# Loading x through GpSimd as bf16 into a ring of eight slots

## The chip, the cores and the metric

The kernel runs on one core of a Trainium2 chip. The metric is the device time of one execution in microseconds. The three runs of the kernel before took 132.04, 132.13 and 132.27 us, median 132.13.

## What is computed

For a matrix x of 1024 samples by 12500 fields (int32, here zeros and ones) and W of 12500 by 16 (float32):

```
m = (x0 > 0).astype(W.dtype)          # 1024 x 12500
s = m @ W                             # 1024 x 16
q = m @ jnp.sum(W * W, axis=-1)       # 1024
y = 0.5 * (jnp.sum(s * s, axis=-1) - q)
```

## The kernel before, in words

x comes transposed, as xT with 12500 rows of 1024 samples. The first 12416 rows are 97 chunks of 128 rows, one row per partition, laid out so that the chunks of one partition lie next to one another in memory; four chunks (a group) are 16 KB in a row for each partition, 2048 KB in all. 84 rows are left over.

Five engines work beside one another, tied by semaphores.

- SyncE (`block.sync`, L99 to L130) issues the loads: W (L101), the 84 left-over rows into `x_edge` (L102), and four groups into the four slots of `x_ring` (int32, L104). In a loop (L111), and then once more behind it (L117), it waits until the masks of a slot have been made and issues the next group into that slot. The last group is issued in three pieces (L121), and the 97th chunk, into `x_edge` again, in three parts of the batch: 512, 256 and 256 samples (L125). In the end it stores the result (L129).
- ScalarE issues one small load: the 84 left-over rows of W (L136).
- GpSimd sets the last block of W to zero (L140), waits for W and squares it (L142, `w_sq`).
- VectorE first prepares the weights, `wq_parts`: W in three bf16 parts (L154 to L160), and minus a half of the row sums of the squares (L163 to L173), again in three. `make_mask` (L176) then compares with zero, into bf16: the left-over rows, then chunk by chunk out of `x_ring` as each group lands (`x_loaded`) and as TensorE has used the masks of that slot (`group_used`, L197). At the end it adds up the three parts (L212), squares (L218) and sums (L222).
- TensorE (L229) multiplies for each chunk the eight 128x128 blocks of its mask, as stationary operand, with 51 columns of weights, and adds up over all chunks in eight banks of PSUM.

`masks` has as many slots as `x_ring`, so at most 16 chunks of either kind are held. The orders of each engine stand in the order in which they are written; there is no other scheduling.

Of the kernel before, what the change touches and what calls it, by code (L numbers as in the profile page):

```python
# [19 lines left out]
BF16 = mybir.dt.bfloat16  # L20
I32 = mybir.dt.int32

P = 128
GROUP = 4
SLOTS = 4
ROUND = GROUP * SLOTS
PARTS = 3


def build(nc: bass.Bass, xT: bass.AP, W: bass.AP, out: bass.AP):  # L30

    FIELDS, BATCH = xT.shape
# [3 lines left out]
    CHUNKS = FIELDS // P  # L36
    REST = FIELDS - CHUNKS * P
    WHOLE = CHUNKS * P
    ROUNDS = CHUNKS // ROUND
    LAST_ROUND = (ROUNDS - 1) * ROUND  # L40
    assert CHUNKS == ROUNDS * ROUND + 1 and ROUNDS >= 3 and 0 < REST < P and BATCH % P == 0

    x_rows = xT[0:WHOLE, :].rearrange("(p c) b -> p c b", c=CHUNKS)
# [3 lines left out]
    PIECES = [(0, 2), (2, 1), (3, 1)]  # L47


    BATCH_PARTS = [(0, TILES // 2), (TILES // 2, TILES // 4), (TILES * 3 // 4, TILES // 4)]  # L50

    with ExitStack() as ctx:
        def sb(name, shape, dt):
            return ctx.enter_context(nc.sbuf_tensor(name, shape, dt))

        def sem(name):
            return ctx.enter_context(nc.semaphore(name))

        x_ring = sb("x_ring", [P, SLOTS, GROUP, BATCH], I32)
        x_edge = sb("x_edge", [P, BATCH], I32)  # L60
        masks = sb("masks", [P, SLOTS, GROUP, BATCH], BF16)
        mask_rest = sb("mask_rest", [P, BATCH], BF16)
        w = sb("w", [P, CHUNKS + 1, FACTORS], F32)
# [13 lines left out]
        w_squared = sem("w_squared")  # L77
        x_loaded = [sem(f"x_loaded{s}") for s in range(SLOTS)]
        piece_loaded = [sem(f"piece_loaded{n}") for n in range(len(PIECES))]
        rest_loaded = sem("rest_loaded")  # L80
        last_loaded = [sem(f"last_loaded{n}") for n in range(len(BATCH_PARTS))]
        prep_done = sem("prep_done")
        mask_ready = sem("mask_ready")
# [8 lines left out]
        def masks_up_to(chunk):  # L92

            return chunk + 2
# [2 lines left out]

        @block.sync
        def _(sp):  # L99

            sp.dma_start(w[:, 0:CHUNKS, :], w_rows).then_inc(w_loaded, 16)  # L101
            sp.dma_start(x_edge[0:REST, :], xT[WHOLE:FIELDS, :]).then_inc(rest_loaded, 16)  # L102
            for s in range(SLOTS):
                sp.dma_start(x_ring[:, s, :, :],  # L104
                             x_rows[:, s * GROUP:(s + 1) * GROUP, :]).then_inc(x_loaded[s], 16)

            with sp.Fori(ROUND, LAST_ROUND, ROUND) as first:
                for s in range(SLOTS):

                    sp.wait_ge(mask_ready, first + (masks_up_to((s + 1) * GROUP - 1) - ROUND))  # L110
                    sp.dma_start(x_ring[:, s, :, :],  # L111
                                 x_rows[:, bass.ds(first + s * GROUP, GROUP), :]).then_inc(x_loaded[s], 16)

            for s in range(SLOTS - 1):
                sp.wait_ge(mask_ready, masks_up_to(LAST_ROUND - ROUND + (s + 1) * GROUP - 1))
                c = LAST_ROUND + s * GROUP
                sp.dma_start(x_ring[:, s, :, :], x_rows[:, c:c + GROUP, :]).then_inc(x_loaded[s], 16)  # L117
            sp.wait_ge(mask_ready, masks_up_to(LAST_ROUND - 1))
            for n, (a, k) in enumerate(PIECES):
                c = LAST_ROUND + (SLOTS - 1) * GROUP + a  # L120
                sp.dma_start(x_ring[:, SLOTS - 1, a:a + k, :],  # L121
                             x_rows[:, c:c + k, :]).then_inc(piece_loaded[n], 16)

            for n, (j, k) in enumerate(BATCH_PARTS):
                sp.dma_start(x_edge[:, j * P:(j + k) * P],  # L125
                             x_rows[:, CHUNKS - 1, j * P:(j + k) * P]).then_inc(last_loaded[n], 16)

            sp.wait_ge(close_done, CLOSE_STEPS)
            sp.dma_start(out, y[:, :]).then_inc(out_stored, 16)  # L129
            sp.wait_ge(out_stored, 16)  # L130
# [6 lines left out]

        @block.gpsimd
        def _(pool):
            nc.gpsimd.memset(w[:, CHUNKS, :], 0.0).then_inc(w_zeroed, 1)  # L140
            pool.wait_ge(w_loaded, 32)
            nc.gpsimd.tensor_tensor(w_sq[:, :, :], w[:, :, :], w[:, :, :], ALU.mult).then_inc(w_squared, 1)  # L142

        @block.vector
        def _(dve):
# [132 lines left out]
```

## Time and profile before

| | |
|---|---|
| Median of 3 runs | 132.13 us |
| Profiled execution: span | 130.3 us |
| TensorE matmul busy | 51.7 us (40%) |
| VectorE busy | 74.1 us (57%) |
| GpSimd busy | 3.9 us (3%) |
| HBM read | 52.00 MB, 399 GB/s over the span |

The profile is of one execution, and its span is the time between its first and its last recorded work; the runs are timed from outside, which is why they are longer. The digits of the 40 slices are tenths of busy time. "SPq" is the queue of SyncE, on which transfers are issued; the time of such an issue is not the time of the transfer. A busy DMA engine means one that has packets under way.

### The profile page before, as it was taken

To read this page: it belongs to the slowest core of one execution; us is meant where nothing else is said; L and a number is where in the kernel's file an instruction comes from. 1 tells how busy PE (TensorE), PEld (TensorE's weight loads), DVE (VectorE), ACT (ScalarE), POOL (GpSimd) and SP (SyncE) were. 2 spreads that over 40 slices of the span, in tenths; PEclk is the share of its full clock that TensorE was granted. 3 is DMA by queue.
4 is the path that set the end of the run, shared out by engine and by line. 5 is a ranking of instruction groups with operands and counts; after the bars stand their busy time and mean duration, and the time that the engine had idled before them with its cause. 6 is when DMAs were issued, how large, how long until landed. Compare 5 with 4: busy or idle time off the path is not lost.

```text
span 130.3 us, 2013 instructions
## 1 busy us (share of the span) xinstructions
PE 51.7 (40%) x784; PEld 38.4 (29%) x784; DVE 74.1 (57%) x115; POOL 3.9 (3%) x6
## 2 busy tenths in 40 slices
PE   0000038860623623623623624623624624624671
PEld 0000036640422422422422412422413412412450
DVE  0399999770752752752752752752742752742984
POOL 0280000000000000000000000000000000000000
DMA  4999999999999999999999999999999999999930
GB/s 111 387 428 408 448 433 408 438 443 397 433 443 413 433 443 413 433 438 418 433 438 418 418 448 423 413 443 428 418 443 428 413 443 433 413 430 408 391 142 1
DMA packets 4663, 52.05 MB, mean 400 GB/s; under 512 B 736, under 2 KB 992, under 8 KB 1588
## 3 DMA queue, kind: packets, MB, share of 16 engines
q1 hardware_dynamic: 4562, 52.00, 95.2%
q8 instruction: 2, 0.03, 0.1%
q10 hardware_dynamic: 98, 0.01, 0.1%
q14 instruction: 1, 0.01, 0.0%
HBM read 52.00 MB, written 0.00 MB: 399 GB/s over the span
## 4 chain that ended last, share of the span: by engine, by line
DMA 83%; DVE 10%; SPq 3%; issue 2%; DVEq 0%
DMA x_ring<-xT_dram 83%; DVE masks L176 9%; SPq L104 1%; SPq L121 1%; DVE sums L212 1%; DVEq L188 0%; SPq L102 0%; SPq L101 0%; DVE sums L218 0%; SPq L111 0%; DVE y L222 0%; DVEq L197 0%
## 5 line engine op out<-in xcount | busy, mean ns | idle before, releaser
L176 DVE TENSOR_SCALAR masks<-x_ring 128x1024 bf16<-128x1024 int32 x96 | 59.9, 688 | 48.4 <-DMA x_ring<-xT_dram 48.4
L229 PE MATMUL acc<-wq_parts,masks 128*128 (+1 forms) x776 | 51.2, 222 | 57.6 <-DVE masks L176 52.0
L229 PEld LDWEIGHTS acc<-wq_parts,masks 128*128 128x128 bf16 x776 | 38.0, 119 | 70.8 <-issue 59.0
L229 PE MATMUL acc<-wq_parts,mask_rest 84*128 84x51 bf16 x8 | 0.5, 220 | 18.1 <-DVE mask_rest L176 18.1
L229 PEld LDWEIGHTS acc<-wq_parts,mask_rest 84*128 84x128 bf16 x8 | 0.4, 117 | 18.1 <-DVE wq_parts L173 18.1
L156 DVE TENSOR_TENSOR w_left<-w,wq_parts 128x1568 f32<-128x1568 f32 x1 | 4.3, 4266 | 0.0
L154 DVE CAST wq_parts<-w 128x1568 bf16<-128x1568 f32 x1 | 1.0, 979 | 5.5 <-DMA w<-W_dram 5.5
L142 POOL TENSOR_TENSOR w_sq<-w 128x1568 f32<-128x1568 f32 x1 | 3.6, 3587 | 4.7 <-DMA w<-W_dram 4.7
L160 DVE TENSOR_TENSOR wq_parts<-w_left,wq_parts 128x1568 bf16<-128x1568 f32 x1 | 1.8, 1794 | 0.0
L163 DVE TENSOR_REDUCE q<-w_sq 128x98 f32<-128x1568 f32 x1 | 1.8, 1777 | 0.0
L158 DVE CAST wq_parts<-w_left 128x1568 bf16<-128x1568 f32 x1 | 1.0, 978 | 0.0
L176 DVE TENSOR_SCALAR masks<-x_edge 128x256 bf16<-128x256 int32 (+1 forms) x3 | 0.9, 335 | 0.0
L176 DVE TENSOR_SCALAR mask_rest<-x_edge 84x1024 bf16<-84x1024 int32 x1 | 0.8, 848 | 0.0
L212 DVE TENSOR_REDUCE sums<-acc 128x34 f32<-128x102 f32 (+1 forms) x3 | 0.7, 292 | 0.0
L173 DVE TENSOR_TENSOR wq_parts<-q_left,wq_parts 128x98 bf16<-128x98 f32 x1 | 0.6, 605 | 0.0
L171 DVE CAST wq_parts<-q_left 128x98 bf16<-128x98 f32 x1 | 0.4, 386 | 0.0
L167 DVE CAST wq_parts<-q_half 128x98 bf16<-128x98 f32 x1 | 0.4, 384 | 0.0
L169 DVE TENSOR_TENSOR q_left<-q_half,wq_parts 128x98 f32<-128x98 f32 x1 | 0.4, 356 | 0.0
L222 DVE TENSOR_REDUCE y<-sums 128x8 f32<-128x136 f32 x1 | 0.3, 294 | 0.0
L218 DVE SCALAR_TENSOR_TENSOR sums<-sums 128x128 f32<-128x128 f32 x1 | 0.3, 292 | 0.0
L165 DVE TENSOR_SCALAR q_half<-q 128x98 f32<-128x98 f32 x1 | 0.2, 211 | 0.0
L140 POOL MEMSET w<- 128x16 f32 x1 | 0.1, 112 | 0.3 <-POOLq L270 0.3
(4 smaller groups left out, 0.4 us busy)
## 6 DMA issues: line engine op xcount, KB each, us to landing
x_ring<-xT_dram SPq DMA_DIRECT2D x23, 2048.0 KB, 16.8
x_ring<-xT_dram SPq DMA_DIRECT2D x1, 1024.0 KB, 14.6
x_ring<-xT_dram SPq DMA_DIRECT2D x2, 512.0 KB, 15.9
w<-W_dram SPq DMA_DIRECT2D x1, 776.0 KB
x_edge<-xT_dram SPq DMA_DIRECT2D x1, 336.0 KB
x_edge<-xT_dram SPq DMA_DIRECT2D x1, 256.0 KB, 16.5
x_edge<-xT_dram SPq DMA_DIRECT2D x2, 128.0 KB, 16.3
w<-W_dram ACTq DMA_DIRECT2D x1, 5.2 KB
```

The source lines that it names most:

```text
L104: sp.dma_start(x_ring[:, s, :, :], x_rows[:, s * GROUP:(s + 1) * GROUP, :]).then_inc(x_loaded[s], 16)
L121: sp.dma_start(x_ring[:, SLOTS - 1, a:a + k, :], x_rows[:, c:c + k, :]).then_inc(piece_loaded[n], 16)
L142: nc.gpsimd.tensor_tensor(w_sq[:, :, :], w[:, :, :], w[:, :, :], ALU.mult).then_inc(w_squared, 1)
L154: nc.vector.tensor_copy(w_part(0), w[:, :, :]).then_inc(prep_done, 1)
L156: nc.vector.tensor_tensor(w_left[:, :, :], w[:, :, :], w_part(0), ALU.subtract).then_inc(prep_done, 1)
L158: nc.vector.tensor_copy(w_part(1), w_left[:, :, :]).then_inc(prep_done, 1)
L160: nc.vector.tensor_tensor(w_part(2), w_left[:, :, :], w_part(1), ALU.subtract).then_inc(prep_done, 1)
L163: nc.vector.tensor_reduce(q[:, :], w_sq[:, :, :], AX_X, ALU.add).then_inc(prep_done, 1)
L173: nc.vector.tensor_tensor(q_part(2), q_left[:, :], q_part(1), ALU.subtract).then_inc(prep_done, 1)
L176: nc.vector.tensor_scalar(dst, src, 0.0, None, ALU.is_gt).then_inc(mask_ready, 1)
L212: nc.vector.tensor_reduce(sums[:, j:j + k, :], acc[:, j:j + k, 0:PARTS * COLS].rearrange("p j (t f) -> p j f t", t=PARTS), AX_X, ALU.add). ...
L229: last = nc.tensor.matmul(acc[:, j, 0:PARTS * COLS], mask[:, j * P:(j + 1) * P], weights, start=start, stop=stop, skip_group_check=True)
```

## The change

All loads of x are issued from GpSimd rather than SyncE. `x_ring` and `x_edge` are bf16, so each of these transfers converts from int32 on its way. SLOTS goes from 4 to 8, for `x_ring` and for `masks`; ROUND is then 32 chunks, and the loop of the reloads has one turn. On GpSimd's queue the first nine loads stand between the memset and the square of W, the later ones behind it. The mask operations are the same, with a bf16 input. SyncE keeps the load of W and the store.

```diff
-SLOTS = 4
+SLOTS = 8
...
-        x_ring = sb("x_ring", [P, SLOTS, GROUP, BATCH], I32)
-        x_edge = sb("x_edge", [P, BATCH], I32)
+        x_ring = sb("x_ring", [P, SLOTS, GROUP, BATCH], BF16)
+        x_edge = sb("x_edge", [P, BATCH], BF16)
...
         @block.sync
         def _(sp):
-
             sp.dma_start(w[:, 0:CHUNKS, :], w_rows).then_inc(w_loaded, 16)
-            sp.dma_start(x_edge[0:REST, :], xT[WHOLE:FIELDS, :]).then_inc(rest_loaded, 16)
-            for s in range(SLOTS):
-                sp.dma_start(x_ring[:, s, :, :],
-                             x_rows[:, s * GROUP:(s + 1) * GROUP, :]).then_inc(x_loaded[s], 16)
...
             sp.wait_ge(close_done, CLOSE_STEPS)
             sp.dma_start(out, y[:, :]).then_inc(out_stored, 16)
...
         @block.gpsimd
         def _(pool):
+
             nc.gpsimd.memset(w[:, CHUNKS, :], 0.0).then_inc(w_zeroed, 1)
+            pool.dma_start(x_edge[0:REST, :], xT[WHOLE:FIELDS, :]).then_inc(rest_loaded, 16)
+            for s in range(SLOTS):
+                pool.dma_start(x_ring[:, s, :, :],
+                             x_rows[:, s * GROUP:(s + 1) * GROUP, :]).then_inc(x_loaded[s], 16)
+
+
             pool.wait_ge(w_loaded, 32)
             nc.gpsimd.tensor_tensor(w_sq[:, :, :], w[:, :, :], w[:, :, :], ALU.mult).then_inc(w_squared, 1)
+
+            with pool.Fori(ROUND, LAST_ROUND, ROUND) as first:
+                for s in range(SLOTS):
+
+                    pool.wait_ge(mask_ready, first + (masks_up_to((s + 1) * GROUP - 1) - ROUND))
+                    pool.dma_start(x_ring[:, s, :, :],
+                                 x_rows[:, bass.ds(first + s * GROUP, GROUP), :]).then_inc(x_loaded[s], 16)
+
+            for s in range(SLOTS - 1):
+                pool.wait_ge(mask_ready, masks_up_to(LAST_ROUND - ROUND + (s + 1) * GROUP - 1))
+                c = LAST_ROUND + s * GROUP
+                pool.dma_start(x_ring[:, s, :, :], x_rows[:, c:c + GROUP, :]).then_inc(x_loaded[s], 16)
+            pool.wait_ge(mask_ready, masks_up_to(LAST_ROUND - 1))
+            for n, (a, k) in enumerate(PIECES):
+                c = LAST_ROUND + (SLOTS - 1) * GROUP + a
+                pool.dma_start(x_ring[:, SLOTS - 1, a:a + k, :],
+                             x_rows[:, c:c + k, :]).then_inc(piece_loaded[n], 16)
+
+            for n, (j, k) in enumerate(BATCH_PARTS):
+                pool.dma_start(x_edge[:, j * P:(j + k) * P],
+                             x_rows[:, CHUNKS - 1, j * P:(j + k) * P]).then_inc(last_loaded[n], 16)
```

The lines taken out of SyncE's part behind its first loads are the same as those added on GpSimd, with `sp` for `pool`.

## Rows read from the trace of the kernel before

**Rows 1.** The page: busy shares, and the DMA line of the 40 slices.
```profile
PE 51.7 (40%) x784; PEld 38.4 (29%) x784; DVE 74.1 (57%) x115; POOL 3.9 (3%) x6
...
DMA  4999999999999999999999999999999999999930
```

**Rows 2.** The chain that ended last: by line, and its last load (start, us).
```profile
DMA x_ring<-xT_dram 83%; DVE masks L176 9%; SPq L104 1%; SPq L121 1%; DVE sums L212 1%; DVEq L188 0%; SPq L102 0%; SPq L101 0%; DVE sums L218 0%; SPq L111 0%; DVE y L222 0%; DVEq L197 0%
...
109.15 16.32 DMA x_ring<-xT_dram
```

**Rows 3.** The waits: who waited for whom, us in total, times, longest us.
```profile
PE acc L229 <- DVE masks L176: 52.0, 22, 3.9
DVE masks L176 <- DMA x_ring<-xT_dram: 48.4, 21, 3.7
```

**Rows 4.** The table by stretches: engines' busy us, PEclk, DMA share, GB/s.
```profile
2.00:3.00 1.00, 0.00 (x0) 0.00 (x0) 0.00 (x0) 0.00 (x0) 1.00 0.54 161
3.00:4.00 1.00, 0.00 (x0) 0.00 (x0) 0.00 (x0) 0.00 (x0) 1.00 1.02 419
...
60.00:80.00 20.00, 8.49 (x130) 6.25 (x128) 9.99 (x16) 0.00 (x0) 1.00 1.01 429
...
2.50:125.50 123.00, 50.55 (x768) 37.55 (x768) 71.25 (x106) 3.59 (x1) 1.00 1.00 422
```

**Rows 5.** The timeline of VectorE and TensorE in 60 to 80 us.
```profile
61.80 2.50 DVE L176 TENSOR_SCALAR masks<-x_ring 128x1024 bf16<-128x1024 int32 x4 [2.40 <-DMA x_ring<-xT_dram]
...
76.49 2.50 DVE L176 TENSOR_SCALAR masks<-x_ring 128x1024 bf16<-128x1024 int32 x4 [2.39 <-DMA x_ring<-xT_dram]
...
62.64 2.33 PE L229 MATMUL acc<-wq_parts,masks 128*128 x32 [2.57 <-DVE masks L176]
```

**Rows 6.** The groups of instructions by form: the masks, busy us, mean ns.
```profile
L176 DVE TENSOR_SCALAR masks<-x_ring 128x1024 bf16<-128x1024 int32 x96 | 59.9, 688 | 48.4 <-DMA x_ring<-xT_dram 48.4
...
L176 DVE TENSOR_SCALAR masks<-x_edge 128x256 bf16<-128x256 int32 x2 | 0.6, 289 | 0.0
```

**Rows 7.** The tile x_ring: durations in ns (min/median/max), and issue to landing.
```profile
L176 DVE TENSOR_SCALAR masks<-x_ring x96: 682/686/695, 17.9 to 125.5; 128x1024 bf16<-128x1024 int32 x96
L111 SPq MOVE x_ring<-xT_dram x16: 29/29/29, 20.5 to 88.8; - x16
...
L104 SPq DMA_DIRECT2D x_ring<-xT_dram x4: 350/467/611, 1.7 to 3.2; - x4
...
DMA to landing us min/median/max: 9.8/16.8/22.9
```

**Rows 8.** The timeline of the start, 0 to 30 us, all engines.
```profile
0.75 0.40 SPq L101 DMA_DIRECT2D w<-W_dram  x1
...
5.58 3.59 POOL L142 TENSOR_TENSOR w_sq<-w 128x1568 f32<-128x1568 f32 x1 [4.73 <-DMA w<-W_dram]
6.55 4.27 DVE L156 TENSOR_TENSOR w_left<-w,wq_parts 128x1568 f32<-128x1568 f32 x1
...
11.86 1.79 DVE L160 TENSOR_TENSOR wq_parts<-w_left,wq_parts 128x1568 bf16<-128x1568 f32 x1
13.57 1.78 DVE L163 TENSOR_REDUCE q<-w_sq 128x98 f32<-128x1568 f32 x1
...
16.86 0.60 DVE L173 TENSOR_TENSOR wq_parts<-q_left,wq_parts 128x98 bf16<-128x98 f32 x1
...
18.72 7.15 PE L229 MATMUL acc<-wq_parts,masks 128*128 x96
```

**Rows 9.** The timeline of the end, from 125.5 us, VectorE and TensorE.
```profile
125.50 0.69 DVE L176 TENSOR_SCALAR masks<-x_ring 128x1024 bf16<-128x1024 int32 x1 [0.58 <-DMA x_ring<-xT_dram]
126.19 0.89 DVE L176 TENSOR_SCALAR masks<-x_edge 128x512 bf16<-128x512 int32 x3
...
126.25 1.15 PE L229 MATMUL acc<-wq_parts,masks 128*128 128x51 bf16 x16 [0.75 <-DVE masks L176]
127.06 0.71 DVE L212 TENSOR_REDUCE sums<-acc 128x68 f32<-128x204 f32 x3
```

## Prediction: what the load from GpSimd does to the time

> **What bounds the kernel now.** I read the page first, for the busy shares and the DMA line of the 40 slices: the vector engine is busy 57% of the span and TensorE 40%, while the DMA engines stand at nine tenths or more from the second slice to the last but two [rows 1]. The chain that ended last says the same by line: 83% of the span is waiting for x_ring to arrive, 9% is masks, the rest crumbs [rows 2]. The waits then show who stands idle for whom: the vector engine 48.4 us for x_ring, in 21 waits, and TensorE 52.0 us for masks, in 22 [rows 3]. Nothing computes for longer than it waits.
>
> The question for a change of the transfers is whether the DMA engines are short of orders or of speed. The table by stretches answers it: between 2.5 and 125.5 us their mean busy share is 1.00, at 422 GB/s, and in 60 to 80 us 1.00 at 429 [rows 4]. They never lack an order. In the same 60 to 80 us the vector engine takes a group of four chunks at 61.80 and the fourth after it starts at 76.49, so a group of 2048 KB takes (76.49 - 61.80) / 3 = 4.90 us [rows 5]. Of that the masks take 4 x 0.687 = 2.75 us by their median of 686 to 688 ns [rows 6, 7], and TensorE 2.33 us [rows 5]. The load is the longest by a factor of nearly two.
>
> The profiled execution has a span of 130.3 us; the median of the runs is 132.13, so 1.8 us lie outside the span. I add my terms to the span and carry the same 1.8 us.
>
> **Loads moved to GpSimd and converted: the steady part.** x keeps its 51.2 MB in HBM; only the bytes written to SBUF halve. The share of 1.00 doesn't say whether an engine is held by what it reads or by what it writes, since before they are equal. A group is 128 runs of 16 KB, eight on each of 16 engines, so one run now takes 4.90 / 8 = 0.61 us, or 27 GB/s on one engine. Three prices are open. If the read decides, a run keeps its 0.61 us and the term is 0. If the write decides, it falls to 0.31 us. If read and write of a converted run don't overlap, it is 0.61 + 0.31 = 0.92 us. No row of this trace shows a converting transfer. I take 0: the engines move the same bytes out of the same memory, the nearest row (429 GB/s at a share of 1.00 [rows 4]) is of this very read, and I see no reason in it why the reading side should have room left. The other two are rivals below.
>
> A rule bears on this. The Trainium skill, Collectives: The Full Stack, under "Why ReduceScatter is half of AllGather", says that a sum made inside a DMA engine runs at half the rate of a copy because it reads two sources for each write, and not because the sum costs cycles. By it the read side would decide here too, and arithmetic in the engine would be free; the sum would stay as it is. No row here shows a transfer that computes.
>
> **The deeper ring.** Eight slots of bf16 take the SBUF of four slots of int32. With four slots the median time from issue to landing is 16.8 us [rows 7], that is 16.8 / 4.90 = 3.4 groups in flight, and the engines are at 1.00 all the same. More in flight brings 0 to the rate. What it buys is cover: about 7 groups x 4.90 = 34 us of orders are ahead of whoever issues the next.
>
> **The start.** Before, SyncE issues w, x_edge and the four ring slots within 3.0 us, one issue at 0.35 to 0.61 us [rows 7, 8], and the DMA engines reach 419 GB/s at 3 us [rows 4]. Afterwards only w (0.78 MB, 1.8 us of 16 engines at 429 GB/s) comes from SyncE; it is in flight from about 2.5 to 4.3 us. GpSimd issues x_edge after its memset, at 0.85 us, then eight slots. What one issue costs on GpSimd no row shows. From below it is SyncE's 0.35 us, from above the one long GpSimd instruction of the trace, 3.59 us [rows 8]. At 0.35 us x is there before w is through: term 0. At 3.59 us the edge's data (issue at 0.85, plus 3.59, plus the some 1.5 us that pass before from the first issue to the first bytes) comes at 5.9, the first slot's at 9.5 instead of some 5, and the DMA engines lose 4 to 5 us less the edge's 0.8, so about 4. From the second slot on each issue is hidden under 4.90 us of transfer. I take an issue of about 1.5 us, nearer to SyncE's end since it is the same kind of work, by which the edge comes at 3.9 and slot 0 at 5.4 while w and the edge keep the engines until some 5.1; with an uneven first start I put **+1.0 us**, between 0 and +4.
>
> **w_sq behind nine issues.** On GpSimd's queue the square of w now stands behind the edge and eight slots. It starts at 5.58 us now, and the vector engine reads it at 13.57 [rows 8]. At 1.5 us an issue it starts at 0.85 + 9 x 1.5 = 14.4 and ends at 18.0; the reduction, and the small steps after it (13.57 to 17.46 before, 3.9 us), end at about 22, 4.5 us late. Meanwhile w_left, which took 4.27 us beside w_sq against 1.79 for the same size alone [rows 8], gets shorter, which brings nothing since w_sq is last. The masks, and TensorE, wait for all this. The cover is the ring: slot 0 must be free again only before the eight slots have landed, at 4.3 + 0.8 + 8 x 4.90 = 44 us. TensorE needs 0.60 us a chunk (96 matmuls in 7.15 us are 12 chunks [rows 8]), 98 chunks in 59 us, so from 22 us it could be done at 81; the data end it at 125. Price: **0**. The cover would be gone at an issue of about 3.8 us.
>
> **The paced issues.** In the loop GpSimd waits for the masks of slot s and then issues its reload. Nothing but later reloads is queued behind this wait. Fifteen full groups, the sixteenth in three pieces and three edge parts are issued like this, each with about 34 us of lead: **0**, unless an issue takes longer than a group's 4.90 us. SyncE has only w and the output left; the output's wait is no longer behind any load. The loop's arithmetic on GpSimd is one or two register steps per issue (29 ns on SyncE [rows 7]): 0.
>
> **The masks.** A mask of 1024 int32 takes 687 ns, of 256 takes 289 [rows 6], so (687 - 289) / 768 = 0.52 ns an element over 156 ns fixed. From bf16 it lies between 156 and 687 ns; I take half of the streaming part, since half of the bytes are read: 156 + 266 = 422 ns. In the steady part that is idle time anyway. On the path it counts only after the last load lands, at 109.15 + 16.32 = 125.47 us [rows 2]: mask of 0.69 us, edge masks of 0.89 together, then the reductions that wait for TensorE [rows 9]. TensorE's 16 steps of that stretch take 1.15 us [rows 9] and start one mask after the landing: the first mask gives 0.27, and then TensorE binds instead of the edge masks. **-0.3 us**, between 0 and -0.5.
>
> **Sum.** 130.3 + 1.0 + 0 + 0 + 0 - 0.3 = 131.0 of span, plus 1.8 gives 132.8 us. Its own range is 131.6 (start 0, tail -0.5) to 136 (start +4).
>
> **Rivals.**
> *Conversion holds the engine (slower).* Place: inside each DMA engine, in each 16 KB run of x. If reading and writing of a converted run follow each other, 0.61 becomes 0.92 us; the x stream of 123 us less 1.8 for w, 121.2 us, becomes 181.8, and the time 132.8 + 60.6 = 193 us. It decides from the first nanosecond over 0.61 a run, as the share is 1.00 already: a tenth more is 12 us. For it: nothing in the trace shows conversion, and no engine has slack to hide it. Against it: reads and writes overlap in the plain transfer, or 27 GB/s read and 27 written at once weren't to be had.
> *The write side was the limit (faster).* A run falls to 0.31 us, the x stream to 61 us, and TensorE, with 98 x 0.60 = 59 us after a start at 18 to 22, becomes the bound: about 79 + 2.5 for the tail + 1.8 = 83 us. A reading side with a little room, say a tenth, gives 122. For it: the halved bytes. Against: see above.
> *GpSimd can't issue in time (slower).* If GpSimd writes its transfers' orders only while the vector engine leaves it alone, an issue and four masks (1.7 to 2.75 us) have to fit one after the other in 4.90 us, and with 34 us of lead over 16 groups in 4.90 + 34/16 = 7.0 us. With an issue of 6 us it is 8.75, and 1.75 x 16 = 28 us are lost: 161 us. For it: w_left beside w_sq took 4.27 for 1.79 us [rows 8], so these two engines do hold each other up. Against: an issue would have to take over 4.3 us, twelve times SyncE's.
> The Trainium skill, SBUF — State Buffer, under "Who interferes with whom", states such a rule: a vector operation in a two-port mode holds a port pair shared with GpSimd and keeps it from writing DMA descriptors. By it this rival's time of 161 us would come about if the issue were that long; the stretched w_left agrees that there is a shared port, and no run here shows it for an issue.
>
> **How the numbers follow.** My forecast (the read decides) 57%, conversion holds the engine 25%, GpSimd can't issue in time 8%, the write side was the limit 10%. The time is the likeliest one's, 132.8 us, with 131.6 to 136 as its own range. The range for 8 in 10 reaches to the unoverlapped conversion: 128 to 196; outside lie the write-bound case nearly whole (9%) and a conversion at twice the time or more (132.8 + 121 = 254 us; 8%). A measurement can tell 0.2%, 0.26 us. Within my own case I split 57% into 10 faster, 12 within 0.2% and 35 slower. Together: faster 20%, same 12%, slower 68%.
>
> **What would show it.** Right: DMA share 1.00 and 420 to 430 GB/s counted on the read side (or half of it, if the page counts written bytes) with groups 4.9 us apart; the vector engine's waits for x_ring grow to about 48 + 96 x 0.26 = 73 us ; masks near 0.42 us; w_sq starts late without TensorE being late at the end. Conversion: share 1.00 but groups further apart than 4.9 us. GpSimd: share under 1.00 in the middle, with the reloads' issues behind one another. Write side: TensorE busy without gaps. My sum is wrong above all if a run's time in the DMA engine changes at all.

## The result, and the profile after

The changed kernel takes 131.12 us (131.03 to 131.20, 4 runs) against 132.20 us before (132.04 to 132.31, 4 runs): a ratio of 0.9912, with a 95% interval of 0.9900 to 0.9925. It is faster by 0.9%, where I had forecast slower with 68%. It lies inside the wide range of 128 to 196 us, but below the 131.6 to 136 us of my own case.

The page of the changed kernel, its busy shares, the DMA lines of the 40 slices, the chain by line, and two groups of instructions; it answers to [rows 1, 2, 6]:

```profile
PE 38.5 (30%) x784; PEld 34.7 (27%) x784; DVE 48.4 (37%) x115; POOL 20.1 (16%) x36
...
DMA  3999999999999999999999999999999999999970
GB/s 96 276 185 215 210 218 220 210 218 218 213 215 218 215 208 225 213 208 225 215 205 225 218 205 220 218 210 220 218 210 223 210 215 215 218 215 206 203 110 1
...
HBM read 52.00 MB, written 0.00 MB: 402 GB/s over the span
...
DMA x_ring<-xT_dram 60%; DMA x_edge<-xT_dram 28%; POOL x_ring L117 3%; DVE masks L177 2%; POOL x_ring L138 1%; POOL x_edge L142 1%; POOL x_edge L115 1%; DVE sums L213 0%; DVE sums L219 0%; DVE y L223 0%; POOL w L114 0%; POOLq L128 0%; DVEq L189 0%; DVEq L198 0%; DVEq L193 0%
...
L177 DVE TENSOR_SCALAR masks<-x_ring 128x1024 bf16<-128x1024 bf16 x96 | 34.5, 422 | 72.4 <-DMA x_ring<-xT_dram 72.4
...
L128 POOL DMA_DIRECT2D x_ring<-xT_dram x8 | 4.5, 564 | 35.0 <-DVE masks L177 34.5
```

The GB/s are now those written to SBUF, half of what is read; HBM read is 52.00 MB as before. A mask takes 422 ns on average, what I had estimated, and the vector engine waits 72.4 us for x instead of 48.4. An issue on GpSimd takes 0.56 us here, and GpSimd waits for masks, not the other way round. The chain that ended last is the load of x nearly alone: 88% of the span.

The timeline of the start, GpSimd's part, TensorE's first chunks and VectorE's group 4; it answers to [rows 8]:

```profile
1.41 0.67 POOL L115 DMA_DIRECT2D x_edge<-xT_dram  x1 [0.43 <-issue]
2.07 4.26 POOL L117 DMA_DIRECT2D x_ring<-xT_dram  x8
6.37 3.42 POOL L122 TENSOR_TENSOR w_sq<-w 128x1568 f32<-128x1568 f32 x1
...
18.81 2.79 PE L230 MATMUL acc<-wq_parts,masks 128*128 x64
...
32.14 1.43 DVE L177 TENSOR_SCALAR masks<-x_ring 128x1024 bf16<-128x1024 bf16 x4 [3.46 <-DMA x_ring<-xT_dram]
```

And the end, which answers to [rows 9, 2]: VectorE's part of the timeline, and the last load of the chain.

```profile
119.72 1.43 DVE L177 TENSOR_SCALAR masks<-x_ring 128x1024 bf16<-128x1024 bf16 x4 [3.43 <-DMA x_ring<-xT_dram]
...
124.70 0.43 DVE L177 TENSOR_SCALAR masks<-x_ring 128x1024 bf16<-128x1024 bf16 x1 [0.81 <-DMA x_ring<-xT_dram]
125.41 0.88 DVE L177 TENSOR_SCALAR masks<-x_edge 128x512 bf16<-128x512 bf16 x3 [0.28 <-DMA x_edge<-xT_dram]
...
127.27 0.29 DVE L223 TENSOR_REDUCE y<-sums 128x8 f32<-128x136 f32 x1
```
```profile
90.06 35.97 DMA x_edge<-xT_dram
```

To see where 0.9 us of span went, I cut each trace at two points where the vector engine begins a group right as it lands: group 4 (the fifth, counted from 0) and group 22 (the last but one). Between them lie 18 groups of pure stream. The two points of the kernel before, and its last operation:

```profile
32.44 2.50 DVE L176 TENSOR_SCALAR masks<-x_ring 128x1024 bf16<-128x1024 int32 x4 [3.73 <-DMA x_ring<-xT_dram]
...
120.47 4.45 DVE L176 TENSOR_SCALAR masks<-x_ring 128x1024 bf16<-128x1024 int32 x7 [2.33 <-DMA x_ring<-xT_dram]
...
128.13 0.29 DVE L222 TENSOR_REDUCE y<-sums 128x8 f32<-128x136 f32 x1
```

In the tables, "group 4" and "group 22" are start times from the timelines, in us; "18 groups" is the time between the two, and "to the end" is the time from group 22 to the end of y.

| kernel | group 4 | group 22 | 18 groups | to the end |
|---|---|---|---|---|
| before | 32.44 | 120.47 | 88.03 | 7.95 |
| after | 32.14 | 119.72 | 87.58 | 7.84 |
| difference | -0.30 | | -0.45 | -0.11 |

The three add up to -0.86 us of the -0.9. Half of the gain is in the middle of the stream, where I had put 0. A third is at the start, where I had put +1.0. Each row is one profiled execution.

### The profile page after: what moved, and what is told of

Read it like the earlier page. It is cut to its first block, busy times and chain, and to the rows that moved or that the text cites. A ratio compares the mean times of both kernels' runs of the same rounds, so it can differ in the third digit from the quotient of the medians.

```text
span 129.4 us, 1931 instructions
## 1 busy us (share of the span) xinstructions
PE 38.5 (30%) x784; PEld 34.7 (27%) x784; DVE 48.4 (37%) x115; POOL 20.1 (16%) x36
## 4 chain that ended last, share of the span: by engine, by line
DMA 88%; POOL 5%; DVE 3%; issue 2%; POOLq 0%; DVEq 0%
DMA x_ring<-xT_dram 60%; DMA x_edge<-xT_dram 28%; POOL x_ring L117 3%; DVE masks L177 2%; POOL x_ring L138 1%; POOL x_edge L142 1%; POOL x_edge L115 1%; DVE sums L213 0%; DVE sums L219 0%; DVE y L223 0%; POOL w L114 0%; POOLq L128 0%; DVEq L189 0%; DVEq L198 0%; DVEq L193 0%
## 5 line engine op out<-in xcount | busy, mean ns | idle before, releaser
L177 DVE TENSOR_SCALAR masks<-x_ring 128x1024 bf16<-128x1024 bf16 x96 | 34.5, 422 | 72.4 <-DMA x_ring<-xT_dram 72.4
L230 PE MATMUL acc<-wq_parts,masks 128*128 (+1 forms) x776 | 38.2, 220 | 69.6 <-DVE masks L177 69.5
L230 PEld LDWEIGHTS acc<-wq_parts,masks 128*128 128x128 bf16 x776 | 34.4, 119 | 73.3 <-issue 46.3
L128 POOL DMA_DIRECT2D x_ring<-xT_dram x8 | 4.5, 564 | 35.0 <-DVE masks L177 34.5
L134 POOL DMA_DIRECT2D x_ring<-xT_dram x7 | 3.7, 530 | 30.0 <-DVE masks L177 30.0
L117 POOL DMA_DIRECT2D x_ring<-xT_dram x8 | 4.3, 571 | 0.0
L138 POOL DMA_DIRECT2D x_ring<-xT_dram x3 | 1.6, 539 | 4.3 <-DVE masks L177 4.3
L142 POOL DMA_DIRECT2D x_edge<-xT_dram x3 | 1.6, 541 | 0.0
L177 DVE TENSOR_SCALAR masks<-x_edge 128x256 bf16<-128x256 bf16 (+1 forms) x3 | 0.7, 249 | 0.4 <-DMA x_edge<-xT_dram 0.3
L115 POOL DMA_DIRECT2D x_edge<-xT_dram x1 | 0.7, 674 | 0.4 <-issue 0.4
L177 DVE TENSOR_SCALAR mask_rest<-x_edge 84x1024 bf16<-84x1024 bf16 x1 | 0.6, 576 | 0.0
```

Of the source, the lines that this page charges most:

```text
L115: pool.dma_start(x_edge[0:REST, :], xT[WHOLE:FIELDS, :]).then_inc(rest_loaded, 16)
L117: pool.dma_start(x_ring[:, s, :, :], x_rows[:, s * GROUP:(s + 1) * GROUP, :]).then_inc(x_loaded[s], 16)
L128: pool.dma_start(x_ring[:, s, :, :], x_rows[:, bass.ds(first + s * GROUP, GROUP), :]).then_inc(x_loaded[s], 16)
L134: pool.dma_start(x_ring[:, s, :, :], x_rows[:, c:c + GROUP, :]).then_inc(x_loaded[s], 16)
L138: pool.dma_start(x_ring[:, SLOTS - 1, a:a + k, :], x_rows[:, c:c + k, :]).then_inc(piece_loaded[n], 16)
L142: pool.dma_start(x_edge[:, j * P:(j + k) * P], x_rows[:, CHUNKS - 1, j * P:(j + k) * P]).then_inc(last_loaded[n], 16)
```

## The experiments

My first theory for the gain was depth: eight groups in flight feed the engines more evenly. Against it stood conversion: the smaller writes. Beside them: what GpSimd's queue costs, and what the shorter masks bring.

**The parts one by one.** Four kernels on one chip.

`cast4`: the changed kernel with four slots.

```diff
-SLOTS = 8
+SLOTS = 4
```

> The changed kernel with SLOTS = 4 again, all else kept (GpSimd, conversion). Depth theory (the stream's groups come 4.87 us apart instead of 4.96 because more of them are in flight): it falls back to about 4.95 us a group and 132.4 us or more. Conversion theory (halved writes let the engines run nearer to their limit, and the shorter masks shorten the end): it stays at 131.1 us, within 0.3.

`pool_plain4`: the move to GpSimd alone.

```diff
-SLOTS = 8
+SLOTS = 4
...
-        x_ring = sb("x_ring", [P, SLOTS, GROUP, BATCH], BF16)
-        x_edge = sb("x_edge", [P, BATCH], BF16)
+        x_ring = sb("x_ring", [P, SLOTS, GROUP, BATCH], I32)
+        x_edge = sb("x_edge", [P, BATCH], I32)
```

> The kernel before with the loads of x issued from GpSimd in the place where the changed kernel has them, but int32 and four slots: the move of the queue alone. If the queue is to blame only for the later start, 132.2 + 1.1 = 133.3 us and masks of 0.69 us; if GpSimd's queue is what makes the stream faster, 131.5 us or less.

`sp_plain6`: the kernel before, deeper.

```diff
-SLOTS = 4
+SLOTS = 6
```

> The kernel before with SLOTS = 6: depth alone, on SyncE, int32. Depth theory: groups 4.87 us apart, and about 130.5 to 131.3 us, without the later start. Conversion theory: 132.2 us, as before.

`pool_plain6`: `pool_plain4` with SLOTS = 6.

> Loads from GpSimd, int32, six slots: everything of the change but the conversion, at the depth that fits. Depth theory: about 131.5 us (later start, faster stream). Conversion theory: 133.3 us, as with four slots. The difference to the changed kernel is what conversion and the shorter masks give.

| kernel | median us | ratio to before (95%) | group 4 | 18 groups | to the end |
|---|---|---|---|---|---|
| cast4 | 130.80 | 0.9881 (0.9865 to 0.9897) | 31.95 | 87.49 | 7.84 |
| pool_plain4 | 133.42 | 1.0088 (1.0068 to 1.0108) | 34.30 | 88.01 | 8.00 |
| sp_plain6 | 132.32 | 1.0003 (0.9994 to 1.0011) | 32.28 | 88.14 | 7.97 |
| pool_plain6 | 132.57 | 1.0023 (1.0000 to 1.0047) | 32.68 | 88.15 | 7.98 |

The depth theory falls: six slots on SyncE bring nothing, and with conversion four slots are as fast as eight. The queue costs little at the start: pool_plain6 is 0.24 us later at group 4 than the kernel before, and no slower after it; its 132.57 us is neither the 131.5 of the one theory nor the 133.3 of the other. The step to bf16 takes 0.5 to 0.6 us out of the 18 groups. And pool_plain4 shows something I had only as a rival: it loses another 1.6 us before group 4. Its 133.42 us is near the 133.3 that I expected, but by luck: I had put it down to slow issues at the start. Its timeline in that stretch, VectorE and GpSimd, and the table by stretches (engines' busy us, PEclk, DMA share, GB/s):

```profile
20.84 4.90 DVE L177 TENSOR_SCALAR masks<-x_ring 128x1024 bf16<-128x1024 int32 x8
...
21.61 5.66 POOL L128 DMA_DIRECT2D x_ring<-xT_dram  x3 [11.91 <-DVE masks L177]
```
```profile
20.00:30.00 10.00, 7.78 (x120) 5.73 (x119) 8.24 (x14) 6.04 (x4) 1.00 0.91 362
```

Three issues take 5.66 us there. The tile x_ring gives their durations (min/median/max in ns):

```profile
L128 POOL DMA_DIRECT2D x_ring<-xT_dram x16: 527/527/4244, 21.6 to 91.2; - x16
```

The first one took 4.24 us, from 21.61 to 25.85, and the unbroken row of masks ended at 20.84 + 4.90 = 25.74. So the issue ended 0.11 us after the masks paused: GpSimd didn't get its orders out while the vector engine ran masks without a gap. The share of the DMA engines falls to 0.91. pool_plain6 has an issue of 4.24 us as well and doesn't lose the 1.6 us; more on that below.

**Is it the conversion or the halved write, and do short masks matter?** Four more, on one chip.

`cast_f32_6`: converts, but writes in full.

```diff
-SLOTS = 8
+SLOTS = 6
...
-        x_ring = sb("x_ring", [P, SLOTS, GROUP, BATCH], BF16)
-        x_edge = sb("x_edge", [P, BATCH], BF16)
+        x_ring = sb("x_ring", [P, SLOTS, GROUP, BATCH], F32)
+        x_edge = sb("x_edge", [P, BATCH], F32)
```

> Loads from GpSimd that convert int32 to float32, so the DMA engines convert but write as many bytes as they read; six slots. Its partner is pool_plain6 (132.57 us, groups 4.896 us apart), which differs by the conversion alone, masks being 0.69 us from either type. If the 0.6% faster groups of the converted stream (4.866 us) come of the halved writes, this one stays at 4.90 us a group and 132.4 to 132.7 us. If they come of the way a converting transfer is carried out, it has 4.87 us and about 131.9 us.

`widen6`: `cast_f32_6` with x seen as bf16 (twice the columns, HALVES), and only a half of each run read.

```diff
-            for s in range(SLOTS):
-                pool.dma_start(x_ring[:, s, :, :],
-                             x_rows[:, s * GROUP:(s + 1) * GROUP, :]).then_inc(x_loaded[s], 16)
+            for s in range(SLOTS):
+                pool.dma_start(slot(s, 0, GROUP), half(s * GROUP, GROUP)).then_inc(x_loaded[s], 16)
...
+        def half(c, k):
+            return x_rows[:, c * HALVES:c * HALVES + k * BATCH]
```

> x's memory taken as bf16, and of each 16 KB run of a group only the first 8 KB are read and converted to float32: half of the reads, all of the writes of cast_f32_6, the mirror image of the change. Half of x is left out, so the result isn't the reference's. If only what is read decides (the forecast's step), a group takes 2.45 us and the vector engine's four masks of 0.69 us become the bound, 2.5 to 2.75 us a group, about 80 us in all. If an engine's read side and write side each have the same limit and run beside one another, it stays at 4.9 us a group, 132 us.

`cast2`: the changed kernel with SLOTS = 2.

> The changed kernel with SLOTS = 2. With two groups in flight the engines drain when the masks of a slot (1.43 us), the issue on GpSimd (0.53 us) and the way to the first bytes (about 1.5 us) take longer than the other slot's 4.87 us less the engines' drift. I expect a start stretched by the preparation (nothing is issued from about 12 to 20 us: some 6 to 8 us lost) and 137 to 142 us. If it is 131 us, depth has no worth at all here.

`cast4_twice`: `cast4` with the masks made twice, once into a spare tile.

```diff
                 for c in range(a, a + k):
+                    nc.vector.tensor_scalar(spare[:, s, c, :], x_ring[:, s, c, :], 0.0, None, ALU.is_gt)
                     make_mask(masks[:, s, c, :], x_ring[:, s, c, :])
```

> cast4 (130.80 us) with each mask of a ring chunk made twice, once into a spare tile: the vector engine is as busy as with int32 (0.84 instead of 0.42 us a chunk), while transfers and queue stay those of the conversion. If the gain of conversion lies in the stream, only the end moves, 130.8 to 131.3 us. If it lies in the shorter masks (they hold up GpSimd's issues, as in pool_plain4, where four issues between 20 and 30 us took 6.0 us and the engines fell to a share of 0.91), it is 132.5 us or more.

| kernel | median us | ratio to before (95%) | group 4 | 18 groups | to the end |
|---|---|---|---|---|---|
| cast_f32_6 | 132.24 | 1.0007 (0.9993 to 1.0021) | 32.48 | 88.12 | 7.99 |
| widen6 | 132.23 | 1.0004 (0.9983 to 1.0026) | | | 8.03 |
| cast2 | 151.43 | 1.1444 (1.1405 to 1.1482) | | | |
| cast4_twice | 132.61 | 1.0041 (1.0025 to 1.0057) | 33.75 | 87.49 | 7.90 |

cast_f32_6 settles the first question: conversion as such costs and gives nothing; its 88.12 us stand beside the 88.15 of pool_plain6, which differs from it by the conversion alone. The gain in the stream comes with the halved write.

widen6 missed my "only the read decides" wholly. Its page and its timeline, of a group near the beginning and of group 22:

```profile
HBM read 26.40 MB, written 0.00 MB: 203 GB/s over the span
```
```profile
36.94 2.50 DVE L182 TENSOR_SCALAR masks<-x_ring 128x1024 bf16<-128x1024 f32 x4 [3.29 <-DMA x_ring<-xT_dram]
...
120.25 1.90 DVE L182 TENSOR_SCALAR masks<-x_ring 128x1024 bf16<-128x1024 f32 x3 [2.41 <-DMA x_ring<-xT_dram]
```

Half of the bytes are read, and a group (number 5 to number 22, 17 groups) still takes (120.25 - 36.94) / 17 = 4.90 us. I count from group 5 here because the last uneven landing, a gap of 5.79 us, comes between groups 4 and 5; in cast_f32_6 a gap of 5.90 us comes between groups 3 and 4. Counted from group 5, cast_f32_6 has 4.90 us too, and the changed kernel 4.87.

So with full writes a group takes 4.90 us, whether all or half is read: the write side sets that pace, before the change too. With a half written it takes 87.58 / 18 = 4.87. What sets this second limit is not shown. The read side is the likely one, since all the kernels at this pace read in full. But every kernel here also passes the same number of elements, so a limit by elements isn't ruled out: no kernel reads a half and writes a half.

cast2 was 9 us slower than the upper end of what I expected. Its stretch 30 to 115 us:

```profile
30.00:115.00 85.00, 23.50 (x480) 21.47 (x480) 21.48 (x60) 7.86 (x16) 1.00 0.97 185
```

The engines move 185 GB/s (370 read) where four slots have 216 at a share of 1.03, and are still counted as busy for 0.97 of the time. A share near 1.00 is no proof that the engines are never short of orders.

cast4_twice shows that the masks' length has no part in the stream: 87.49 us, as in cast4. All of its 1.8 us are lost before group 4. GpSimd's part of its timeline, its longest issue, and the DMA lines of 16 to 34 us in 40 slices of 0.45 us:

```profile
21.05 6.06 POOL L129 DMA_DIRECT2D x_ring<-xT_dram  x3 [11.91 <-DVE masks L178]
```
```profile
L129 POOL DMA_DIRECT2D x_ring<-xT_dram x16: 527/528/4819, 21.1 to 90.6; - x16
```
```profile
DMA  9599979997998999889940094199699969997998
GB/s 255 109 255 237 218 164 255 237 218 164 255 237 182 200 237 255 182 182 255 237 91 0 0 237 55 18 273 255 127 218 255 237 146 218 273 200 164 237 273 182
```

The issue of 4.82 us ends at 25.87, again 0.12 us after the last mask of the row (25.32 + 0.43 = 25.75), and the engines stand still from about 25.5 to 26.3 us. The Trainium skill, SBUF — State Buffer, under "A bandwidth-pool intuition that's wrong (but worth ruling out)", describes such an issue beside a vector copy as blocked until the vector operation's end and some 115 ns more; these two rows, with 0.11 and 0.12 us, agree. But the end that counts here is that of the whole unbroken row, not of the mask that was running when the issue began.

**Cover, a further halving, and an attempt to start sooner.** The last four, on one chip.

`cast8_again`: the changed kernel, unedited.

> The changed kernel once more, unedited, beside the others of this set: 131.1 us. It is the base for the two variants with many slots, and shows whether four slots (130.80 us in the first set) are really as good as eight or better.

`cast6_twice`: `cast4_twice` with SLOTS = 6.

> cast4_twice with six slots instead of four: masks made twice, conversion, GpSimd. In cast4_twice one issue on GpSimd took 4.8 us while the vector engine made masks without a pause, and the engines ran dry at 25 us. If the loss of 1.8 us is that late issue, two more slots cover it: the long issue is still there, the stream has no hole, and the time is 131.0 to 131.4 us. If busier masks cost in another way, it stays at 132.6 us.

`cast_u8_8`: the changed kernel with a ring of bytes.

```diff
-        x_ring = sb("x_ring", [P, SLOTS, GROUP, BATCH], BF16)
-        x_edge = sb("x_edge", [P, BATCH], BF16)
+        x_ring = sb("x_ring", [P, SLOTS, GROUP, BATCH], mybir.dt.uint8)
+        x_edge = sb("x_edge", [P, BATCH], mybir.dt.uint8)
```

> The changed kernel with the ring as uint8: the same reads, writes a quarter of the reads instead of a half. Halving the writes brought groups from 4.897 to 4.866 us (cast_f32_6, which converts but writes in full, had 4.896). If fewer written bytes make the stream faster step by step, 4.85 us a group; if the read's limit is reached already, 4.866 us. The masks are longer than 0.42 us (one byte in, so I expect 0.69 us), which costs up to 0.3 us at the end. 130.8 to 131.6 us.

`cast4_early`: `cast4` with the memset later.

```diff
-            nc.gpsimd.memset(w[:, CHUNKS, :], 0.0).then_inc(w_zeroed, 1)
             pool.dma_start(x_edge[0:REST, :], xT[WHOLE:FIELDS, :]).then_inc(rest_loaded, 16)
             for s in range(SLOTS):
                 pool.dma_start(x_ring[:, s, :, :],
                              x_rows[:, s * GROUP:(s + 1) * GROUP, :]).then_inc(x_loaded[s], 16)
+                if s == 0:
+                    nc.gpsimd.memset(w[:, CHUNKS, :], 0.0).then_inc(w_zeroed, 1)
```

> cast4 with the memset behind GpSimd's first two issues, so that x's first load is issued 0.1 to 0.5 us sooner and the small load of W, which waits for the memset, about 1.2 us later. If x's first bytes fill engines that were idle, up to 0.4 us less than cast4 (130.4 us); if the engines are kept busy by W's large load anyhow, 130.8 us.

| kernel | median us | ratio to before (95%) | group 4 | 18 groups | to the end |
|---|---|---|---|---|---|
| cast8_again | 130.87 | 0.9900 (0.9877 to 0.9924) | 31.69 | 87.66 | 7.83 |
| cast6_twice | 131.72 | 0.9958 (0.9944 to 0.9973) | 32.13 | 87.07 | 8.09 |
| cast_u8_8 | 131.25 | 0.9903 (0.9880 to 0.9927) | 32.29 | 87.54 | 7.93 |
| cast4_early | 135.86 | 1.0271 (1.0246 to 1.0296) | | | |

cast8_again and cast4 have overlapping intervals: no depth from four slots up is better, and none of my variants beats the changed kernel clearly. cast6_twice still has its issue of 4.81 us, but group 4 lands at 32.13 instead of 33.75, and its DMA line of 20 to 34 us has no empty slice: two more slots cover it, which is what depth is for here.

```profile
DMA  6998959699695959969596996959899897998959
```

Its span of 129.2 us is 1.8 shorter than cast4_twice's 131.0, its median only 0.9 shorter, because 2.3 us of its time lie outside the span and not 1.7; I don't know why, and expected 131.0 to 131.4. A quarter of the written bytes (cast_u8_8) gives 87.54 us, no gain over a half: the second limit stands. Its masks take 0.69 us again and it has one issue of 4.26 us; with eight slots that costs nothing clear of the scatter.

cast4_early failed instructively. Its timeline: the small load of W on ScalarE's queue, the first operation that needs W, and GpSimd's reloads; then the stretch 26 to 28 us:

```profile
2.73 0.61 ACTq L109 DMA_DIRECT2D w<-W_dram  x1
...
11.60 0.98 DVE L155 CAST wq_parts<-w 128x1568 bf16<-128x1568 f32 x1 [11.60 <-DMA w<-W_dram]
...
23.70 5.45 DVE L177 TENSOR_SCALAR masks<-x_ring 128x1024 bf16<-128x1024 bf16 x16
25.79 5.07 POOL L128 DMA_DIRECT2D x_ring<-xT_dram  x4 [10.56 <-DVE masks L177]
```
```profile
26.00:28.00 2.00, 2.00 (x51) 2.00 (x49) 2.00 (x7) 2.00 (x1) 1.00 0.00 0
```

5 KB issued at 2.73 us instead of 1.01 arrive at 11.60 instead of 5.51 (cast4). I had expected a gain of at most 0.4 us, or none. The packets show why it went otherwise: in cast4 the small load's 98 packets go out between 3 and 5 us, 63 of them between 4 and 5. Here they share the engines with x: the large load of W is through by 5 us, and these lines of the small load's queue, of 6 to 8 and of 8 to 10 us, stand beside 57 and 48 packets of x.

```profile
q10 hardware_dynamic: 39, 0.00, 2.7%
q10 hardware_dynamic: 36, 0.00, 2.7%
```

The preparation ends 6 us later, all four slots are full by then, and two whole microseconds go by without a transfer; the first reload is held once more until the masks pause (its longest issue is 3.48 us and ends at 25.79 + 3.48 = 29.27, the masks at 29.15).

## Why the prediction was wrong

Two steps failed. My terms were +1.0 for the start, 0 for the stream and -0.3 for the end, in sum +0.7 us; measured are -0.30, -0.45 and -0.11, in sum -0.86. Of the 1.56 us between the sums the start has 1.30 and the stream 0.45; the end takes back 0.19. With the start right and the stream at 0 the sum would have been -0.6 us, faster; with the stream right and the start at +1.0 it would have been +0.25, still on the slow side.

**The steady part of the load: its mechanism failed.** I put 0, because read and write had the same bytes and I let the read decide. The write decided: with full writes a group takes 4.90 us even when only half is read (widen6), with smaller writes 4.87 (after; 87.54 / 18 = 4.86 in cast_u8_8). The halved write frees the difference: 0.45 us over 18 groups between the two main traces, 0.5 to 0.6 against pool_plain6 and cast_f32_6. The five kernels that write in full, of those with a row in the tables, have 88.01 to 88.15 us, all the others but cast6_twice 87.49 to 87.66 and that one 87.07, so the sign is sure, though each is one profiled execution. My rival "the write side was the limit" had the mechanism and grossly the wrong size: 0.6% and not a half. Why the write side is the slower by so little, no run shows.

**The start: mis-sized, with the wrong sign, and it turned the forecast.** I put +1.0 us, on issues of 1.5 us. They take 0.53 to 0.67, so w_sq starts at 6.37 and not 14.4. (The first starts at 1.41 us and not at 0.85.) The move alone costs 0.24 us at group 4 (pool_plain6), or 0.04 by cast_f32_6, which has the same queue and full writes: no more than the scatter between executions, within my bounds of 0 to 4. With the halved write the start even comes out 0.30 us ahead of before; five groups at 0.03 explain 0.15 of the 0.54 between pool_plain6 and the changed kernel, and the rest stays open, as group 4 in the kernels with small writes, cast4_twice aside, scatters from 31.69 to 32.29.

**The end: right in sign, too large.** I put -0.3 and it is -0.11. I had let everything land at 125.47. In fact the 97th chunk's last part comes 1.3 us behind the 96th chunk: the chain after ends with x_edge, landing at 126.04, and before its masks of 0.69 and 0.89 us covered that arrival. Shorter masks mostly uncover a wait. cast_u8_8, with small writes but masks of 0.69 us, has 7.93 us to the end, so the shorter masks give about 0.09 of the 0.11.

**The masks and the depth: right.** 422 ns a mask, and it makes no difference to the stream whether they are shorter or longer (cast4_twice). Depth gives nothing to the rate (sp_plain6); that I drew this from the share of 1.00 was luck, as cast2 shows.

**TensorE's pace: misread.** I took 0.60 us a chunk out of 96 matmuls in 7.15 us [rows 8]. That was the vector engine's pace of masks: now 64 matmuls take 2.79 us, 0.35 a chunk. It entered the rival that didn't come, and the price of 0 for the late w_sq, where a faster TensorE only adds room. (A slip of counting, without effect: the group at 76.49 us [rows 5] is the third after the one at 61.80, and I did divide by 3.)

**The rivals.** That conversion holds the engines is ruled out by cast_f32_6, and with it goes the upper part of my range and a quarter of my chances. That GpSimd can't issue in time I had tied to an issue longer than 4.3 us and thought remote; issues of 4.2 to 4.8 us exist. They come once, when the vector engine works off its backlog without a pause, and cost 1.6 to 1.8 us with four slots. The mechanism of this rival is thus real, but it acts in the backlog only and not once a group. The changed kernel escapes because its short masks reach a pause soon: its longest issue is 0.80 us, from 20.34 to 21.14, and its row of eight masks ends at 18.26 + 2.76 = 21.02. Its eight slots would cover a longer one, as cast_u8_8 shows. 68% for slower was too bold for a sum of +0.7 us whose largest terms no row of the trace showed.

## What to carry to other kernels

A stream that loads at full rate has a read side and a write side, and here only experiments that halved one and not the other told them apart; converting to a smaller type on the way relieves the writes, and pays only as far as the next limit leaves room (here 0.6%). Where the sign of a forecast hangs on a term that no row shows, give it a chance near even. Ask of a load issued from GpSimd where the vector engine has a backlog without a pause, and give it the slots to cover one issue as long as that backlog. Cut two traces at the same landings and compare the pieces before giving a small difference to a cause.

## What I had not expected of the hardware

- TensorE's granted clock fell in some executions of the same kernel and not in others. In the profiled one it is 1.00 up to about 25 us and then 0.50, the lower of its two levels (2.4 and 1.2 GHz), with the engine busy 2.98 of 5 us in the stretch before and 1.56 of 5 in the next; in cast8_again it stays at 1.00 with the same work. The four timed runs of the changed kernel had mean clocks of 0.595, 0.598, 1.00 and 0.603 and took 131.08, 131.20, 131.15 and 131.03 us: no price. The stretches of the changed kernel, and then of cast8_again:

```profile
20.00:25.00 5.00, 2.98 (x73) 2.55 (x70) 2.45 (x8) 1.87 (x3) 0.97 1.04 218
25.00:30.00 5.00, 1.56 (x32) 1.43 (x32) 1.43 (x4) 0.53 (x1) 0.50 1.03 215
30.00:115.00 85.00, 26.64 (x544) 24.32 (x544) 24.50 (x69) 9.01 (x17) 0.50 1.03 216
```
```profile
30.00:115.00 85.00, 26.65 (x545) 24.34 (x546) 24.86 (x70) 8.98 (x17) 1.00 1.03 216
```

- Converting int32 to float32 or to bf16 inside the DMA engines cost no measurable time at 428 and 432 GB/s read.
- With two slots in flight the DMA engines count as busy for 0.97 of the time while moving 14% less (185 against 216 GB/s at a share of 1.03).
- A load of 5 KB issued 1.7 us later landed 6.1 us later, its packets between those of the big loads.
